# Four graph layers over 128 graphs: turns without a loop, bias rows by TensorE, and a GRU in tanh form

## What was changed

- The loop is gone: all 37 turns are written out on each engine, and every wait is on a constant.
- The five vectors are two rows each in `bias_rows` (fp32r; the rounded value and the rest). `row_bias` multiplies two rows of ones by them into the bank, ahead of (msg, b_t, out) or between (rel) the products; `column_bias` does it the other way round for hh_n. VectorE's adds for msg, b_t and rel and GpSimd's add of `x3` and `b2` are gone.
- ScalarE reads message (Relu) and gate (Tanh) from the bank, at earlier places of its order than before.
- GpSimd's two `0.5 t + 0.5` steps of the GRU are gone: VectorE computes `(tanh_r + 1) * bank` with half of `hh`'s last third, `(tanh_z + 1) * h_less_n`, and then `0.5 * gru + candidate`.
- `x3` has two buffers and is made by two steps straight from the banks, in place of two adds and one joint step; `bank[1]` and `bank[6]` are free at `x3_ready`, where it was `conv_rel_ready`.
- At the start a broadcast to two partitions replaces that to 128, and VectorE prepares `bias_rows`.

```diff
 class Group:
...
     def upto(self, back=0):
-        count = self.n - back + 1
-        return min(count, GROUPS) if self.loop is None else self.loop.plus[count]
+        return min(self.n - back + 1, GROUPS)
...
-def turns(engine, turn):
-    for t in range(LOOP_FROM):
-        turn(Turn(None, t))
-    with engine.Fori(0, (LOOP_TO - LOOP_FROM) // UNROLL, 1) as body:
-        loop = Loop(engine, engine.snap(body * UNROLL + LOOP_FROM))
-        for t in range(UNROLL):
-            turn(Turn(loop, t))
-    for t in range(LOOP_TO, TURNS):
-        turn(Turn(None, t))
+def turns(turn):
+    for t in range(TURNS):
+        turn(Turn(t))
...
+            def row_bias(out, name, graphs=PER, start=True):
+                return pe.matmul(out, ones[0:2, :].bitcast(F32R),
+                                 bias_rows[:, ROW[name], :].unsqueeze(1).to_broadcast([2, graphs, P]),
+                                 start=start, stop=False, skip_group_check=True)
+
+            def column_bias(out, name):
+                return pe.matmul(out, bias_rows[:, ROW[name], :],
+                                 ones[0:2, :].bitcast(F32R).unsqueeze(1).to_broadcast([2, PER, P]),
+                                 start=True, stop=False, skip_group_check=True)
...
-                    per_graph(bank[3], lambda b: h0[g % 2][:, b, :], lambda b: weight("msg")).then_inc(message_done, 1)
+                    row_bias(bank[3][:, :, :], "msg")
+                    per_graph(bank[3], lambda b: h0[g % 2][:, b, :], lambda b: weight("msg"), start=False).then_inc(message_done, 1)
...
-                    per_graph(bank[3], lambda b: h1[:, b, :], lambda b: weight("W_t")).then_inc(gate_done, 1)
+                    row_bias(bank[3][:, :, :], "b_t")
+                    per_graph(bank[3], lambda b: h1[:, b, :], lambda b: weight("W_t"), start=False).then_inc(gate_done, 1)
...
-                    if t.B1.past(0): pe.wait_ge(gate1_summed, t.B1.upto())
-                    if t.A1.past(0): pe.wait_ge(message_summed, t.A1.upto())
-                    split_product(bank[3][:, :, :], "hh", 2 * P, h0_hi[g % 2][:, :, :], h0_lo[g % 2][:, :, :])
+                    if t.B1.past(0): pe.wait_ge(gate1_ready, t.B1.upto())
+                    if t.A1.past(0): pe.wait_ge(message_ready, t.A1.upto())
+                    column_bias(bank[3][:, :, :], "hh_n")
+                    split_product(bank[3][:, :, :], "hh", 2 * P, h0_hi[g % 2][:, :, :], h0_lo[g % 2][:, :, :], start=False)
...
                     two_products(bank[1], h2_col_hi, h2_col_lo, rel_root_hi, rel_root_lo, 0)
+                    row_bias(bank[1][:, 1:PER:2, :], "rel", 2, start=False)
...
-                    two_products(bank[6], h2_col_hi, h2_col_lo, rel_root_hi, rel_root_lo, 2).then_inc(rel_done, 1)
+                    two_products(bank[6], h2_col_hi, h2_col_lo, rel_root_hi, rel_root_lo, 2)
+                    row_bias(bank[6][:, 1:PER:2, :], "rel", 2, start=False).then_inc(rel_done, 1)
...
-                    per_graph(bank[5], lambda b: silu[0][:, b, :], lambda b: weight("W2", P, 0 * P), stop=False)
+                    row_bias(bank[5][:, :, :], "out")
+                    per_graph(bank[5], lambda b: silu[0][:, b, :], lambda b: weight("W2", P, 0 * P), start=False, stop=False)
...
+                    act.activation(message[g % 2][:, :, :], bank[3][:, :, :], ACT.Relu).then_inc(message_ready, 1)
...
+                    act.activation(gate_tanh[:, :, :], bank[3][:, :, :], ACT.Tanh, scale=0.5).then_inc(gate1_ready, 1)
...
-                    dve.tensor_tensor(message[g % 2][:, :, :], bank[3][:, :, :], row("msg"), ALU.add).then_inc(message_summed, 1)
...
-                    dve.tensor_tensor(gate_tanh[:, :, :], bank[3][:, :, :], row("b_t"), ALU.add).then_inc(gate1_summed, 1)
...
-                    dve.tensor_tensor(x3[:, 0:2, :], bank[1][:, 1:PER:2, :], row("rel")[:, 0:2, :], ALU.add)
-                    dve.tensor_tensor(x3[:, 2:4, :], bank[6][:, 1:PER:2, :], row("rel")[:, 2:4, :], ALU.add).then_inc(conv_rel_ready, 1)
+                    dve.scalar_tensor_tensor(out=x3[g % 2][:, 0:2, :], in0=bank[1][:, 1:PER:2, :], scalar=0.0,
+                                             in1=x2_h2[:, 0:2, :], op0=ALU.max, op1=ALU.add)
+                    dve.scalar_tensor_tensor(out=x3[g % 2][:, 2:4, :], in0=bank[6][:, 1:PER:2, :], scalar=0.0,
+                                             in1=x2_h2[:, 2:4, :], op0=ALU.max, op1=ALU.add).then_inc(x3_ready, 1)
...
-                    dve.scalar_tensor_tensor(out=x3[:, :, :], in0=x3[:, :, :], scalar=0.0,
-                                             in1=x2_h2[:, :, :], op0=ALU.max, op1=ALU.add).then_inc(x3_ready, 1)
...
-                    pool.tensor_tensor(x3_b2[:, :, :], x3[:, :, :], row("out"), ALU.add).then_inc(x3_b2_ready, 1)
...
-                    pool.tensor_scalar(candidate[:, :, :], candidate[:, :, :], 0.5, 0.5, ALU.mult, ALU.add).then_inc(gate_r_ready, 1)
-                    pool.tensor_scalar(gate_z[:, :, :], gate_z[:, :, :], 0.5, 0.5, ALU.mult, ALU.add).then_inc(gate_z_ready, 1)
```

More of the change, by code:

```diff
@@ L47 @@
 TURNS = GROUPS + LAG["C"]
-UNROLL = 4
-LOOP_FROM, LOOP_TO = 8, GROUPS - UNROLL
 LN_EPS = 1e-5
@@ L73, with __init__ @@
      "se", "gamma", "beta", "eps", "h0", "h1", "h2", "h3", "w0", "w1", "w2", "w3"])}
-ROW = {"msg": 0, "b_t": 1, "rel": 2, "out": 3}
+ROW = {"msg": 0, "b_t": 1, "rel": 2, "out": 3, "hh_n": 4}
+HH_N = slice(SPLIT["hh"] + 2 * P, SPLIT["hh"] + 3 * P)
 class Group:
[L82 to L85, removed]
+    def __init__(self, n):
+        self.n = n
+        self.real = 0 <= n < GROUPS
+        self.first = n == 0
     def at(self):
-        return self.n if self.loop is None else self.loop.first + self.n
+        return self.n
     def __mod__(self, places):
@@ L93, in past, with __init__ @@
     def past(self, back):
-        return self.loop is not None or self.n >= back
+        return self.n >= back
     def upto(self, back=0):
-        count = self.n - back + 1
-        return min(count, GROUPS) if self.loop is None else self.loop.plus[count]
+        return min(self.n - back + 1, GROUPS)
     def steps(self, step, back=0):
-        count = 2 * (self.n - back) + step
-        return count if self.loop is None else self.loop.first * 2 + count
+        return 2 * (self.n - back) + step
     def transfers(self, places, back=0):
[L109 to L118, removed]
-class Turn:
[L124 to L128, removed]
-def turns(engine, turn):
-    for t in range(LOOP_FROM):
-        turn(Turn(None, t))
-    with engine.Fori(0, (LOOP_TO - LOOP_FROM) // UNROLL, 1) as body:
-        loop = Loop(engine, engine.snap(body * UNROLL + LOOP_FROM))
-        for t in range(UNROLL):
-            turn(Turn(loop, t))
-    for t in range(LOOP_TO, TURNS):
-        turn(Turn(None, t))
+        return 16 * ((self.n - back) // places + 1)
+class Turn:
+    def __init__(self, t):
+        self.N, self.A1, self.A2, self.B1, self.B2, self.C = (Group(t - LAG[s]) for s in LAG)
+        self.next_x = Group(t - LAG["N"] + 1)
+        self.next_adj = Group(t - LAG["A2"] + 1)
+        self.next_rows = Group(t - LAG["B1"] + 1)
+def turns(turn):
+    for t in range(TURNS):
+        turn(Turn(t))
 def graph_layers(nc, d_x, d_adj, d_adj_rows, d_weights, d_split, d_columns, d_rows, d_out):
@@ L167, in graph_layers @@
         columns = sb("columns", [P, len(COLUMN)])
-        rows = sb("rows", [P, len(ROW), P])
+        bias_rows = sb("bias_rows", [2, len(ROW), P], F32R)
         identity = sb("identity", [P, P])
@@ L194, in column @@
             return columns[first:first + parts, COLUMN[name]:COLUMN[name] + n]
-        def row(name):
-            return rows[:, ROW[name], :].unsqueeze(1).to_broadcast([P, PER, P])
         x_in = ring("x_in", 4)
@@ L216, in graph_layers @@
         x2 = sb("x2", [P, PER, P])
-        x3 = sb("x3", [P, PER, P])
+        x3 = ring("x3", 2)
         result = sb("result", [P, PER, P])
@@ L234, in graph_layers @@
         h1n = sb("h1n", [P, PER, P])
+        rows, row_n = x1[0:2, :, :], h1n[0:2, 0, :]
         h1 = sb("h1", [P, PER, P])
@@ L283, in graph_layers @@
         pool_setup = signal("pool_setup")
-        dve_setup = signal("dve_setup")
+        dve_setup, bias_setup = signal("dve_setup"), signal("bias_setup")
         w1_transposed, w1_turned_ready, gram_made = signal("w1_transposed"), signal("w1_turned_ready"), signal("gram_made")
@@ L312, in graph_layers @@
         se_done, left_ready, right_ready = signal("se_done"), signal("left_ready"), signal("right_ready")
-        message_done, message_summed, message_ready = signal("message_done"), signal("message_summed"), signal("message_ready")
+        message_done, message_ready = signal("message_done"), signal("message_ready")
         dist_done, affinity_ready, masked_ready = signal("dist_done"), signal("affinity_ready"), signal("masked_ready")
@@ L337, in graph_layers @@
         rel_done, rel_ready, conv_rel_done = signal("rel_done"), signal("rel_ready"), signal("conv_rel_done")
```

(90 more changed lines are left out.)

24 lines of the change are left out of this document (3 added, 21 removed).

## What the kernel has to compute

```python
# layer 0
h = relu(bn(conv1d(x, conv1_w))); h = bn(conv1d(h, conv2_w, taps=17)); x_conv = relu(h + x)
A = exp(-dist) * adj                      # dist of a 3-wide embedding
msg = relu(x @ w_msg.T + b_msg)
x_nmp = A @ msg
gi = concat(x_conv, x_nmp) @ w_ih.T + b_ih ; gh = x @ w_hh.T + b_hh
r = sigmoid(gi_r + gh_r); z = sigmoid(gi_z + gh_z)
n = tanh(gi_n + r * gh_n)
out = (1 - z) * n + z * x
# layer 1
f_hom = adj @ ((x @ theta) * norm) * norm ; f_het = x @ W_h
gate = sigmoid(x @ W_t + b_t)
out = elu(gate * f_hom + (1 - gate) * f_het)
# layer 2
h = layer_norm(x) * gamma + beta
out = x + relu((adj @ h) @ W_rel + b_rel + h @ W_root)
# layer 3
h = silu(rmsnorm((epsilon * x + adj @ x) @ W1 + b1))
out = h @ W2 + b2
```

## Where the time went without the edit

| | before |
|---|---|
| median of 3 | 1344.08 us (1339.82 to 1344.29) |
| the profiled execution | 1343.85 us, its span 1342.1 us |
| mean granted TensorE clock | 0.973 |
| PE busy | 1237.4 us, 92% |
| DVE busy | 1166.9 us, 87% |
| ACT busy | 824.6 us, 61% |
| POOL busy | 719.4 us, 54% |
| the chain that ended last | PE 80%, DVE 10%, issue 6%, POOL 1%, ACT 1% |

### One profiled run, no edit

How to read it: one execution, slowest core, us unless ns; L and a number is a source line. 1 busy time by engine, 2 the same in 40 slices (tenths; PEclk the granted TensorE clock), 3 DMA queues, 4 the chain that set the end, 5 groups by cost and what they waited for, 6 DMA issues and landing times.

```text
span 1342.1 us, 27131 instructions
## 1 busy us (share of the span) xinstructions
PE 1237.4 (92%) x8476; PEld 1123.8 (84%) x8476; DVE 1166.9 (87%) x3137; ACT 824.6 (61%) x1702; POOL 719.4 (54%) x750
## 2 busy tenths in 40 slices
PE   2989999999989999999999999999999999998665
PEld 2978888889989888888988898898889988987554
DVE  6588999999989999899998999899999999998762
ACT  1556666766766666666657667566766766665432
POOL 4454655556565556556545565655556566554320
PEclk9999999999999999999999999999999999999686
DMA  4010100011010000110000000100010100000000
GB/s 145 17 33 24 33 9 25 32 33 33 33 34 18 16 32 32 34 32 32 26 16 25 32 32 32 34 9 25 32 32 33 33 33 25 25 1 17 9 9 16
DMA packets 19293, 38.38 MB, mean 29 GB/s; under 512 B 2256, under 2 KB 2256, under 8 KB 19024
## 3 DMA queue, kind: packets, MB, share of 16 engines
q1 hardware_dynamic: 19152, 36.57, 8.2%
HBM read 28.18 MB, written 8.39 MB: 27 GB/s over the span
## 4 chain that ended last, share of the span: by engine, by line
PE 80%; DVE 10%; issue 6%; POOL 1%; ACT 1%; DMA 1%; POOLq 0%; SPq 0%; DVEq 0%; ACTq 0%
PE bank L398 20%; PE bank L410 17%; PE bank L412 16%; PE bank L411 16%; DVE rms_diag L1161 4%; PE bank L404 4%; PE bank L667 3%; PE bank L693 2%; PE bank L618 2%; DVE hom L1151 2%; DVE h0n L992 1%; DMA rows<-in_rows_dram 1%; POOL norm_scale L1297 1%; DVE norm_stats L980 0%; DVE perceptron L1186 0%
## 5 line engine op out<-in xcount | busy, mean ns | idle before, releaser
L410 PE MATMUL bank<-c_hi,weights_hi 128*128 128x256 f32 (+1 forms) x544 | 165.8, 305 | 10.6 <-issue 10.2
L1381 POOL TENSOR_SCALAR candidate<-candidate 128x512 f32<-128x512 f32 x32 | 83.2, 2599 | 154.4 <-ACT candidate L903 154.4
L411 PE MATMUL bank<-c_lo,weights_hi 128*128 128x256 f32 (+1 forms) x544 | 157.6, 290 | 0.0
L412 PE MATMUL bank<-c_hi,weights_lo 128*128 128x256 f32 (+1 forms) x544 | 157.4, 289 | 0.0
L1355 POOL TENSOR_TENSOR rms_scale<-mean_square,minus_half 128x4 f32<-128x4 f32 x32 | 33.3, 1042 | 220.1 <-DVE mean_square L1120 220.1
L1297 POOL TENSOR_TENSOR norm_scale<-norm_scale,minus_half 128x4 f32<-128x4 f32 x128 | 133.4, 1042 | 10.7
L398 PEld LDWEIGHTS bank<-weights,silu 128*128 128x128 f32 x1024 | 128.3, 198 | 10.5 <-DVE silu L1197 5.2
L398 PE MATMUL bank<-weights,silu 128*128 128x128 f32 x1024 | 129.2, 282 | 3.5 <-DVE silu L1197 3.4
L410 PEld LDWEIGHTS bank<-c_hi,weights_hi 128*128 128x128 f32 x544 | 104.8, 193 | 11.9 <-issue 11.7
L411 PEld LDWEIGHTS bank<-c_lo,weights_hi 128*128 128x128 f32 x544 | 105.1, 193 | 0.1
L881 ACT ACTIVATE rms_wide<-bank 128x512 f32<-128x512 f32 x32 | 19.2, 599 | 139.0 <-PE bank L667 139.0
(11 more groups left out here) (226 smaller groups left out, 4444.4 us busy)
## 6 DMA issues: line engine op xcount, KB each, us to landing
x_in<-in_x_dram SPq DMA_DIRECT2D x32, 256.0 KB, 2.7
adj<-in_adj_dram SPq DMA_DIRECT2D x32, 256.0 KB, 2.9
adj_rows<-in_adj_rows_dram SPq DMA_DIRECT2D x32, 256.0 KB, 3.5
out_dram<-result SPq DMA_DIRECT2D x32, 256.0 KB, 2.1
perceptron<-in_split_dram SPq DMA_DIRECT2D x1, 1088.0 KB, 10.2
perceptron<-in_split_dram SPq DMA_DIRECT2D x1, 944.0 KB, 5.5
weights<-in_weights_dram SPq DMA_DIRECT2D x1, 640.0 KB, 6.6
rows<-in_rows_dram SPq DMA_DIRECT2D x1, 256.0 KB, 8.2
```

What stands on the lines that cost most here:

```text
L410: pe.matmul(out, a_hi, hi, start=start, stop=False, skip_group_check=True)
L411: pe.matmul(out, a_hi, lo, start=False, stop=False, skip_group_check=True)
L412: return pe.matmul(out, a_lo, hi, start=False, stop=stop, skip_group_check=True)
L1381: pool.tensor_scalar(candidate[:, :, :], candidate[:, :, :], 0.5, 0.5, ALU.mult, ALU.add).then_inc(gate_r_ready, 1)
```

## Forecast, written ahead of the run

The prediction took the matmul engine (PE) to bound the kernel, with DVE nearly as full. Its terms summed as 1344 + 37 - 28 - 15 - 6 = 1332 us, between 1310 and 1351.

## On the chip

New time over old: 1.0434, so slower.

The changed kernel takes 1401.1 us (1400.5 to 1402.1), against 1343.9 us for the one before on the same chip: 1.0434 times as long, 95% interval 1.0412 to 1.0455. Slower by 57 us, where 12 us less had been forecast.

What follows compares the result with a forecast made beforehand.

Steps and rivals of the forecast that it cites:

- The price of the products: On PE, per turn: four added 512-column products and two of 256, 5 x 0.23 = 1.15 us; 37 us over 32 turns.
- TensorE's wait for rms_diag: In the steady turns: the wait of 0.93 us a turn, 29.9 us in all, closes nearly wholly, -28 us.
- The loop: At the loop's edges: 10.2 us of issue idle in four places and slow matmuls behind them go, -15 us together.
- the term of 5 us: Behind the loop's four gaps: 13 matmuls take 2.80 us where 1.55 would do; four times 1.25 is 5.
- Filling and draining: Waits occurring once or twice: shorter GRU chain, small row load, x3 without extra additions; estimated at -6 us.
- The feared delay of ScalarE's h1: Earlier message reading delays h1 and the hom product half a microsecond a turn; with half the rms_diag wait closing, 1362 us.

## Looking back

### Why the prediction was wrong

The main cause of the 57 us: the vectors are added by products of two rows in a stream of products of 128 rows, and each of these 192 products costs TensorE nearly 0.4 us at its two edges, besides its own time. With the same products over 128 rows, 126 of them zero, the kernel takes 1329.5 us instead of 1401.1. Leaving the six products of a turn out gives 1310.2 us. TensorE is the bound, busy for 999.95 of 1000 us in the steady part, so all of it reaches the end.

Point by point:

- **The price of the products, the step that failed.** The prediction took each new 512-column product at 0.23 us, the distance between two neighbours of 128 rows, and came to 37 us for all. With its edges, one costs 0.63 us (0.09 us before it, 0.43 to the next start, 0.11 in the products behind it), and one of 256 columns 0.51 us instead of 0.12. That is 4 x 0.63 + 2 x 0.51 = 3.5 us a turn, or 113 us over 32 turns. Without the products the kernel was 91 us faster and not 113: 0.46 us a turn of the wait for rms_diag opened again, about 15 us, and the rest, about 7 us, was not taken apart. The rows that the price was taken from showed two neighbours of 128 rows, while `row_bias` and `column_bias` in the diff multiply two rows.
- **The mechanism behind it.** The weight load of a two-row product, and of the product behind it, starts only together with its own matmul, where loads between products of 128 rows start 0.23 us earlier, beneath the one in flight. Issued twice in a row, the second two-row product adds 0.23 us and no edge: 43.7 us in all for 192 more. With the products over 64 rows the time is 1402.0 us, over 96 it is 1332.2. The Trainium skill, "TensorEngine Tiling (Array Packing)", Key Properties, says that changing the tiling mode drains TensorE; its list of Available Configurations has row tilings of 64 and of 32 rows beside the full array. The runs agree with that in that 64 rows pay and 96 do not. That it is this mode which switches here stays an inference; the runs show the cost and between which heights its step lies.
- **TensorE's wait for rms_diag, a VectorE step, right.** It was forecast to close for 28 of 29.9 us; 26.5 us closed. Freeing VectorE and GpSimd took it from 29.3 to 11.2 us, and the new products, which stand ahead of the waiting one, took most of what was left. There are three of them between the sum of squares and that product (b_t, hh_n and the first of rel), where the prediction counted two.
- **The loop, right.** The edges cost 15.3 us in the turns that hold them, where 15 was forecast from the issue idle and the products behind it at a granted clock of 0.50. (The 2.80 us behind one gap hold 12 products of 264 columns and not 13; at 0.125 us each, their distance once the granted clock is back, they would take 1.5, so the term of 5 us stays.) Written out alone, the kernel before gets 19.9 us faster; 3.8 us of this lie behind the last turns, where no edge is.
- **Filling and draining, forecast as -6 us, not found.** All that the change does beside the loop and the products is worth 1323.8 - 1310.2 = 13.6 us. TensorE's waits other than the one for rms_diag sum to 59.6 us with the loop alone written out and to 59.8 with these parts added, so none of the waits that occur once or twice became shorter on balance. The 13.6 us come mostly from the steady turns: there the product of rms_diag starts 0.48 us behind the one ahead of it instead of 1.06, and 0.19 us of that gain are lost again to the next point.
- **The feared delay of ScalarE's h1, there but small.** The prediction named it as the strongest way to slower, at half a microsecond a turn on the hom product, and put it at nothing in its sum. It shows at another product, the turning of `h2nn`, which needs the bank that ScalarE's h1 is read from: that product starts 0.10 us behind the end of the reading in 28 of 32 turns, and loses 0.19 us each time, 5.3 us in all. No table of waits has it. That the earlier reading of `message` causes it is read from ScalarE's order, and no run puts that reading back alone.

The sum from the runs: 1343.7 - 19.9 (loop) - 13.6 (VectorE, GpSimd and ScalarE parts) + 19.3 (six products over 128 rows) + 71.6 (two rows in place of 128) = 1401.1 us. The term of the products alone turned the sign. That the forecast of 1332 us is so near to the 1329.5 of the kernel with 128 rows is partly luck: 5 us more from the loop stand against the 6 us that were not found and the 5 us of the delay.

One more thing follows. Even over 128 rows the new products and all that goes with them do not pay: writing out the loop alone gives 1323.8 us (1322.5 to 1326.5), and with the rest of the change added, the products padded, it is 1329.5 (1327.6 to 1331.6).

### What to carry to other kernels

A matmul that is cheap in columns is not cheap if its height differs from its neighbours': here products of 2 or 64 rows and 512 columns in a stream of 128 rows cost 0.63 us instead of 0.23, and padding with zero rows to 96 or 128 made them ordinary. The cost does not shrink with the columns: a product of 256 pays the same 0.4 us. Price a new instruction by rows of its own shape and with its neighbours, by starts of the product before and the one behind it, and where no such row exists widen the range. When an engine is busy the whole time, a change is judged by what it adds there: VectorE lost 90 us of work and GpSimd 168, and with the six products left out this was worth 13.6 us. Test the parts of a change apart, as here the loop alone was better than the whole.

### What the runs showed of the hardware

- The cost of a change of height has a step, not a slope: 1401.1 us with 2 rows, 1402.0 with 64, 1332.2 with 96, 1329.5 with 128.
- It is paid at the edge, not in the product: two neighbours of two rows take 0.66 us together, one alone 0.43.
- It does not show as a wait. PE stands at 999.95 us busy in 1000, and PE's table of waits has no row for it; it is seen in the distances between starts, in fewer matmuls per stretch (6632 against 6788), and in the idle time of the weight loads ("0.37 <-issue").
- A short real wait can hide in the same way. The 0.17 us that the product of `h2nn` waits for its bank have no row either, since the product ahead counts as under way for 0.28 us while products of its kind start 0.12 us apart.
- VectorE's `rms_diag`, a multiplication of 128x512, took 1.79 us with GpSimd at work beside it all the time, 1.22 us where GpSimd was at work for 0.67 us of it, and 0.68 us without.
